# Three slot numbers of an attention step: the turn of the maxima one slot later, the turn of the attention and its division one slot sooner

### What is the reference?

```python
logits = jnp.einsum('bhqd,bhkd->bhqk', Q, Kh) + b      # + mask by length
weights = jax.nn.softmax(logits, axis=-1)
out = jnp.einsum('bhqk,bhkd->bhqd', weights, Vh)
x = x + jnp.tanh(g_xattn[0]) * out                     # out back as rows
...
x = x + jnp.tanh(g_ffn[0]) * experts(layernorm(x))     # 2 of 8 experts for each row
```

### What does the change do?

Three conditions change, in the step functions of ScalarE, TensorE and VectorE. MT is made in slot 6 rather than 5 and copied in slot 7 rather than 6; OT is made in slot 8 rather than 9, and the division that reads it stands in slot 9 rather than 10. The addition to the residual stays in slot 11.

```diff
@@ ScalarE @@
-                        if s == 6 and st.on(1) and st.l >= 0:
+                        if s == 7 and st.on(1) and st.l >= 0:
                             take_maxima(st)
@@ TensorE @@
-                        if s == 5 and st.on(1) and st.l >= 0:
+                        if s == 6 and st.on(1) and st.l >= 0:
                             turn_maxima(st)
-                        if s in (7, 9) and st.on(-1):
+                        if s in (7, 8) and st.on(-1):
                             name, src = ("DT", sumT) if s == 7 else ("OT", attT)
@@ VectorE @@
                             dve.reciprocal(rsum[:, :, :], sums).then_inc(took, 1)
-                        if s == 10 and st.on(-1):
+                        if s == 9 and st.on(-1):
 
                             b, before = turn_of(st, "DT")
                             dve.wait_ge(s_took[b], before + 1)
```

### What did one profiled run look like?

The page is one execution under the profiler, slowest core; times in us unless marked ns, Lnnn a source line. Parts: engine busy times, 40 slices in busy tenths (PEclk is TensorE's granted clock), DMA queues, the critical chain, the costliest instruction groups (busy, mean ns, idle before and its releaser), DMA issues. The chain is left out here.

```text
span 1833.9 us, 33174 instructions
## 1 busy us (share of the span) xinstructions
PE 1732.6 (94%) x9754; PEld 1047.6 (57%) x9755; DVE 1360.4 (74%) x3003; ACT 1190.3 (65%) x2049; POOL 1231.4 (67%) x1399
## 2 busy tenths in 40 slices
PE   2889999999999999999999999999699999999997
PEld 1344555555555555555554555554578778777886
DVE  5767888878888778788787877872566776767765
ACT  4457677676776767767677677766356666666664
POOL 1348567585775857757666676664568888888886
PEclk9999999999999999999999999999699999999999
DMA  7879899898998989989989897874458788887784
GB/s 156 143 133 188 163 172 187 128 214 146 171 185 130 210 150 171 186 128 206 155 164 191 138 199 106 182 128 144 143 121 170 152 161 159 177 156 150 155 165 74
DMA packets 173099, 291.45 MB, mean 159 GB/s; under 512 B 38014, under 2 KB 42110, under 8 KB 172976
## 3 DMA queue, kind: packets, MB, share of 16 engines
q1 hardware_dynamic: 138704, 219.88, 61.6%
q0 software_dynamic: 32960, 67.68, 18.7%
q10 hardware_dynamic: 1312, 2.38, 1.1%
HBM read 127.09 MB, written 71.63 MB: 108 GB/s over the span
## 5 line engine op out<-in xcount | busy, mean ns | idle before, releaser
L1167 DVE TENSOR_REDUCE bank<-bank 128x1 f32<-128x512 f32 x1024 | 695.9, 690 | 246.0 <-PE bank L911 237.8
L755 ACT ACTIVATE prob<-bank 128x512 f32<-128x512 f32 x1024 | 593.1, 597 | 363.7 <-PE bank L899 362.8
L659 POOL TENSOR_TENSOR prob<-prob 128x512 f32<-128x512 f32 x252 | 315.9, 1295 | 325.3 <-PE bank L830 325.3
L899 PE MATMUL bank<-stB,stack_a_then_w_hi 100*128 100x512 f32 x1024 | 476.9, 467 | 20.4 <-ACT prob L755 13.7
L911 PE MATMUL bank<-stack_a_then_w_hi,stB 98*128 98x512 f32 x1024 | 423.4, 416 | 23.5 <-DVE bank L1167 11.5
L899 PEld LDWEIGHTS bank<-stB,stack_a_then_w_hi 100*128 100x128 f32 x1024 | 193.5, 189 | 253.8 <-ACT prob L755 175.6
L663 POOL TENSOR_TENSOR prob<-prob 128x512 f32<-128x512 f32 x252 | 315.5, 1296 | 0.0
L830 PE MATMUL bank<-prob,vin 128*32 128x512 f32 x2048 | 273.6, 606 | 0.7 <-ACT prob L755 0.7
L1439 POOL DMA_INDIRECT out_dram<-yout,scatter_ids x144 | 227.7, 1581 | 52.5 <-issue 39.0
L911 PEld LDWEIGHTS bank<-stack_a_then_w_hi,stB 98*128 98x128 f32 x1024 | 198.1, 194 | 74.2 <-DVE bank L1167 42.2
L1412 POOL DMA_INDIRECT rows_in<-xn_rows,gather_ids x152 | 179.1, 1178 | 59.4 <-issue 44.3
(11 more groups left out here) (205 smaller groups left out, 2177.5 us busy)
## 6 DMA issues: line engine op xcount, KB each, us to landing
stB<-regrouped_then_w SPq DMA_DIRECT2D x192, 256.0 KB, 5.7
stack_a_then_w_hi<-regrouped_then_w SPq DMA_DIRECT2D x183, 256.0 KB, 6.4
x_k_then_w<-in_x_dram SPq DMA_DIRECT2D x16, 1024.0 KB, 7.9
x_k_then_w<-in_ctx_dram SPq DMA_DIRECT2D x16, 1024.0 KB, 11.6
vin<-in_ctx_dram SPq DMA_DIRECT2D x16, 1024.0 KB, 8.4
xres<-in_x_dram SPq DMA_DIRECT2D x16, 1024.0 KB, 6.4
out_dram<-xres SPq DMA_DIRECT2D x16, 1024.0 KB, 7.4
xn_rows<-xn SPq DMA_DIRECT2D x60, 256.0 KB, 5.5
```

The costliest lines, as they stand in the source:

```text
L659: pool.tensor_tensor(first[:, j, :], first[:, j, :], more[:, j, :], ALU.add).then_inc(s_acc, 1)
L755: act.activation(prob_of(st, 0, u)[:, j, :], psS[j % 2][:, :], ACT.Exp).then_inc(s_exp, 1)
L899: pe.matmul(psS[j % 2][:, :], stA[0:100, g, j, kt * P:(kt + 1) * P], stB[0:100, g, j, :], start=True, stop=True).then_inc(s_qk, 1)
L1167: dve.tensor_reduce(mx[:, s // 4, s % 4:s % 4 + 1], psM[s % 2][:, :], AX.X, ALU.max).then_inc(s_mx, 1)
```

### What were the times without the change?

| | before |
|---|---|
| median of 3 runs | 1835.96 us (1834.97 to 1836.04) |
| profiled execution, its own time | 1835.64 us |
| its span in the trace | 1833.9 us |
| TensorE matmul busy | 1732.6 us (94%) |
| VectorE busy | 1360.4 us (74%) |
| GpSimd busy | 1231.4 us (67%) |
| ScalarE busy | 1190.3 us (65%) |

### What happened to the run time?

New time over old: 0.9964, so close to no change.

| | before | after |
|---|---|---|
| median | 1835.87 us (1834.12 to 1838.66, 8 runs) | 1828.91 us (1826.81 to 1832.34, 8 runs) |
| span of the profiled execution | 1833.9 us | 1827.3 us |

The ratio is 0.9964, with a 95% interval from 0.9955 to 0.9973: the kernel became faster by 7.0 us, and 14 us had been forecast. 1828.91 us lies in the range that was given; the size is off by a factor of two.

The account below looks back on a forecast made before the run. TensorE was taken to bound the kernel, its late starts alone counting. 16 x 0.5 + 32 x 0.3 - 16 x 0.1 = 16 us, less edges 14 us, gave 1822 us, 8 times in 10 between 1812 and 1836.

Parts of the forecast that it names:

- The gain of slot 13: Second matmul of slot 13 starts 0.62 us after the first, 0.32 unhindered; moving VectorE's division sooner gains the 0.30 us.
- The sum of a plain step: In the 32 attention steps without queries or routing, 0.3 us was to come back per step.
- the wait of slot 9: Slot 9's logits matmul starts 0.17 us late; this moves to the attention's turn in slot 8, with about 0.05 us more.
- Steps with routing: In the 16 steps that route, VectorE has no pause from slot 11 on; about 0.5 us each may come back.
- Steps with queries: Every fourth step ScalarE also normalises queries and TensorE waits for an exponential; 0.1 us lost in each of 16 steps.
- The sum: Over the attention steps: 16 x 0.5 + 32 x 0.3 - 16 x 0.1 = 16 us gained; 14 us after edges.
- The strongest way to the other side: Attention's turn waits 0.2 us more for its bank in 64 steps, slot 13 waits anew: 1849 us; slower by over 0.2%: 0.13.
- The step length of about 18.6 us: Length the prediction gave for one attention step, in which TensorE starts late at two places near the change.

### Why was the prediction half right?

**The main cause of the outcome.** An attention step has 16 slots. In each, TensorE makes two logits matmuls (L899, then its partner L911), and some slots carry a turn besides, of the row maxima of the logits or of the attention, which is a transpose by TensorE into one of two shared banks. Two of the moves help, and the late copy of the maxima takes most of their gain back. The division one slot sooner, alone, brings the kernel from 1837.0 to 1821.5 us. With the attention's turn one slot sooner as well it takes 1810.0 us. With the turn of the maxima moved too, but its copy left in its old slot, it takes 1812.7 us. The whole change, in which ScalarE's copy stands one slot later, took 1828.9 us (beside 1835.9 us before). The attention's turn and the turned maxima use the same bank; in slot 8 the turn comes to a bank that ScalarE is still reading, and TensorE loses 0.29 us in every step (slot 8 is 1.20 us long with the late copy, 0.91 us without).

**The gain of slot 13: right.** The prediction said that the division delays VectorE's reductions and that slot 13 would give back 0.30 us. It gave back 0.28 us (2.05 to 1.77 us). What it took for needed was not needed: the attention's turn doesn't have to come sooner for that. With the division alone moved, slot 13 fell to 1.76 us, though VectorE then stands idle for 0.95 us until the turn is done.

**The sum of a plain step: this is the step that failed.** For a step without queries or routing, the prediction counted the 0.30 us of slot 13 in full. It said that the wait of slot 9 would move to the attention's turn "with about 0.05 us more", and left this out of its sum; it had no term at all for slots 5 to 7, where the turn of the maxima was moved. In fact slots 5 to 12 grew by 0.19 us: slots 5 to 7 by 0.14, slots 8 and 9 by 0.03, slots 10 to 12 by 0.02. Two things make up most of it.

- A turn that stands alone in its slot costs more than its own 0.36 us. Where a slot's first logits matmul directly follows the last one of the slot before, its partner starts 0.24 us later; behind a turn, the values (matmuls of values and probabilities) or a wait, 0.31 to 0.34 us later. The turn of the maxima (L866) stood right behind the values of slot 5 (L830), and the two shared one such larger spacing, in slot 6. From the kernel before:

```profile
723.58 1.07 PE L830 MATMUL bank<-prob,vin 128*32 128x512 f32 x8
724.58 0.60 PE L866 MATMUL bank<-ident,regrouped_then_w 128*8 128x128 f32 x4
724.93 0.48 PE L899 MATMUL bank<-stB,stack_a_then_w_hi 100*128 100x512 f32 x1
725.25 0.39 PE L911 MATMUL bank<-stack_a_then_w_hi,stB 98*128 98x512 f32 x1
725.48 0.39 PE L899 MATMUL bank<-stB,stack_a_then_w_hi 100*128 100x512 f32 x1
725.72 0.40 PE L911 MATMUL bank<-stack_a_then_w_hi,stB 98*128 98x512 f32 x1
```

  In the kernel after there are two, in slots 6 and 7:

```profile
721.09 1.06 PE L830 MATMUL bank<-prob,vin 128*32 128x512 f32 x8
722.08 0.50 PE L899 MATMUL bank<-stB,stack_a_then_w_hi 100*128 100x512 f32 x1
722.42 0.40 PE L911 MATMUL bank<-stack_a_then_w_hi,stB 98*128 98x512 f32 x1
722.66 0.60 PE L866 MATMUL bank<-ident,regrouped_then_w 128*8 128x128 f32 x4
```

  The logits matmuls of slot 7 then start at 723.02 and 723.36 us, 0.34 us apart, where it was 0.24 us (725.48 to 725.72). With the copy put back and the wait gone, slots 5 to 7 still took 3.39 us, 0.11 us more than before.

- The wait itself moved as forecast, but both of its sizes were too small. What left slot 9 was 0.27 us and not 0.17: this is what slots 8 and 9 lost when the maxima alone were moved (2.80 to 2.53 us), as the wait also widens the spacing of the pair behind it. What came to the attention's turn is 0.29 us and not 0.22 (0.17 + 0.05). So only 0.03 us of it is a net loss, but it is a loss that the change need not have had: with the attention's turn and the division moved and the maxima left alone, slots 8 and 9 take 2.54 us. The copy ended at 724.63 us, and the turn's weight load, the first that can show the wait's end, began 0.11 us later:

```profile
724.04 0.19 PEld L911 LDWEIGHTS bank<-stack_a_then_w_hi,stB 98*128 98x128 f32 x1
724.74 0.42 PEld L932 LDWEIGHTS bank<-ident,regrouped_then_w 128*128 128x128 f32 x4 [0.51 <-issue]
```

  The distance is 0.11 us in all 39 of the steps without queries that were measured. The Trainium skill says under "Perfetto Trace Analysis", section "Per-instruction lifecycle: what the profiler-reported window actually captures", that on every engine the wait for a semaphore and the way of its signal lie outside the window that the profile reports; a gap of 0.11 us between the two rows agrees with it.

The account of a plain step closes: 0.28 us gained in slot 13, 0.19 us lost ahead of it, 0.1 us left, where 0.3 was forecast for half of the steps.

**Steps with routing: too high, for the same reason and for one more.** For the steps in which VectorE also routes rows, 0.5 us was forecast; step starts show 0.21 us. VectorE's share was put too high: with the division alone moved, these steps gained 0.36 us, nearly all of it in slot 13 (2.12 to 1.76 us). The growth of slots 5 to 12, 0.18 us here, took half of that. That these steps gain 0.52 us with the copy put back, close to the forecast, is luck, as the wait that leaves slot 9 is part of it.

**Steps with queries: the size was right, the place was not.** For the steps in which ScalarE also normalises queries, 0.1 us lost was forecast, where TensorE waits for an exponential; 0.11 us was lost in slots 5 to 13. It stands in slots 5 to 7 (3.28 to 3.42 us), while slots 8 to 13 took 0.03 us less (7.33 to 7.30). That slot 13 gives nothing back there (1.55 and 1.57 us) was seen rightly. The size is luck in part.

**The sum.** By the starts of its logits matmuls the whole attention stage became 5.1 us shorter, where the prediction's terms add up to 16 us. Of the 11 us between, some 6 are the 32 plain steps (0.1 for 0.3 us each) and some 5 the 16 that route. The rest of the 6.6 us by which the span shrank lies behind the stage, where the code is the same (from the last logits matmul to the end 558.2 us before, 556.4 after, 557.5 to 558.0 in the four kernels with parts of the change); it was not followed further, and no run shows that it comes from the change. The strongest way to the other side, 1849 us, assumed 0.2 us of wait on top of the old one and a new wait in slot 13. The wait for the bank is real, but it cost only 0.03 us more than the one that it replaced, and slot 13 found no new wait. The step length of about 18.6 us is that of the shortest kind of step; the mean is 18.9 us, and the sum doesn't use it.

**How the profile hides such a wait.** Ends of matmuls are modelled there, and by them the matmul ahead of the turn is over at 724.67 us (724.27 + 0.40), so a wait that delays the turn by 0.26 us (0.50 for 0.24 us) leaves only 0.10 us between the two rows. The list of TensorE's waits in the stage (200 to 1300 us) has the turns' line L932 with only two single waits, 0.8 and 0.6 us. The wait appears in the list of the weight loads' idle time, as "issue" (us in total, times, longest us), from the kernel after:

```profile
PEld bank L932 <- issue: 29.0, 56, 0.9
```

With the copy put back, no row for L932 is among the list's first nine, down to 6.1 us. Such a row is not yet proof of a wait: the kernel before has one with 47.8 us, for the turn behind the values, where nothing but the matmuls ahead held it up. And while the time fell, the busy time of the first logits matmul rose from 476.9 to 485.1 us. That matmul busy time is a poor measure of how far a kernel is from its limit, as matmuls are pipelined, is said in the Trainium skill, "Trainium Kernel Development and Optimization", section "Performance Expectations"; these two numbers agree.

### What carries over to other kernels?

When work that shares a buffer is moved, look at the pair and not at each piece: a producer moved one slot sooner and the reader of the buffer's last content moved one slot later meet in the middle, and each of the two can be a gain alone (8.8 us for the maxima, 27 us for the attention's turn with its division, of which the division alone gives 15.5) while together they give 7. The attention's turn without the division was not run. Before two moves of a schedule are made in one change, write down for each buffer when its last reader ends and when its next writer is ready, by starts in the timeline, and add the hand-over (0.11 us here). Sum start-to-start distances slot by slot, with every extra of a stand-alone turn, and not idle times.

### What did the hardware show that was not expected?

The spacing of a pair of 512-column logits matmuls depends on what stands ahead of it: 0.23 to 0.24 us when another logits matmul does, 0.31 to 0.34 us behind a turn, the values or a wait (medians by slot, kernels before and after). That makes about 0.1 us of each of these interruptions, although they differ in length; both spacings were in the rows before, and what decides between them was overlooked. Why it is so, no run shows. It also explains the 0.10 us by which slot 9 fell, unforeseen, when the maxima alone were moved and its wait went away.
